# Sums of the feed-forward input and the gated biases made ahead of the expert steps, and a rebuilt ending

### What is the reference?

```python
# x: (4, 1024, 256); 16 experts, the best 4 per token; layernorm has no weights
x = x + layernorm(attention(layernorm(x)))
def ffn(x):                       # x is layernorm of the x above, M = 4096 tokens
    t = x * rsqrt(mean(x * x) + EPS) * norm_w
    G = softmax of the 4 largest of t @ gate_w.T + gate_b, 0 elsewhere     # M x 16
    h = t @ w1[e].T + b1[e]
    a, b = min(h[..., ::2], 7), clip(h[..., 1::2], -7, 7)
    y[e] = (a * sigmoid(1.702 * a) * (b + 1)) @ w2[e].T + b2[e]
    return x + sum over e of G[:, e] * y[e]
x = x + layernorm(ffn(layernorm(x)))
```

### What was edited?

The feed-forward input times its scale and the gates times `b2` are summed by VectorE, per batch, between the last batch's row stagings (`early_sums`), and SyncE stores these sums to the first array of results, which therefore isn't zeroed any more; the input's mean is left out, since it is the same for a whole row and the last layernorm takes it away. The gate columns and their splits, the transposes and bias matmuls move there too, and ScalarE and VectorE start the steps after the four stores. GpSimd clears a part of the split gates before the last batch's scatters. In the ending the 16 loads, each of half a batch of one array, are issued at once into buffers of their own; TensorE adds the two arrays in PSUM through an identity, 512 columns to a matmul; ScalarE scales straight into the output buffer, and VectorE and GpSimd share the addition of X. Moments, powers and scaling follow each other by half batches.

```diff
@@ -389,9 +403,8 @@
                 load_expert(r, r)
             sp.wait_ge(zeros_ready, 1)
-            for of in sums:
-                sp.dma_start(of.rearrange("(p n) d -> p n d", p=P),
-                             zero_rows[:, 0:D].unsqueeze(1).to_broadcast([P, N // P, D])).then_inc(sums_zeroed, 16)
+            sp.dma_start(sums[1].rearrange("(p n) d -> p n d", p=P),
...
@@ -407,6 +420,13 @@
             for n in range(P // E):
                 sp.dma_start(b2_f[n * E:(n + 1) * E, :], b2).then_inc(b2_loaded, 16)
+            def send_early(b):
+                sp.wait_ge(early_ready, TB * (b + 1))
+                sp.dma_start(sums_dram[0][b * P:(b + 1) * P, :], early[b % 2]).then_inc(early_sent[b % 2], 16)
+            for b in range(B - 1):
+                send_early(b)
             sp.wait_ge(tables_ready, 1)
             sp.wait_ge(pads_written, 16 * (E + 1))
...
+            sp.wait_ge(early_sent[0], 32)
             for c in range(RING):
                 load_tile(0, c)
+            send_early(B - 1)
             with sp.Fori(1, ROUNDS) as m:
                 for c in range(RING):
                     load_tile(m, c)
...
-                    load_results(b, n)
-            store(0, 0)
...
-            for n in range(2):
-                store(B - 1, n)
-            for n in range(2):
-                sp.wait_ge(out_stored[n], 16 * B)
+            def load_results(i, h):
+                of = slice(h % 2 * 2 * PAIR, (h % 2 + 1) * 2 * PAIR)
+                sp.dma_start(got[:, i, h * 2 * PAIR:(h + 1) * 2 * PAIR],
+                             sums_dram[i][h // 2 * P:(h // 2 + 1) * P, of]).then_inc(got_loaded[h], 16)
+            for i in range(2):
+                for c in range(i, RING, 2):
+                    sp.wait_ge(result_sent[c], 32 * ROUNDS)
+                load_results(i, 0)
+            for h in range(1, HALVES):
+                for i in range(2):
+                    load_results(i, h)
+            by_pool = 0
+            for h in range(HALVES):
+                by_pool += POOL_PAIRS[h]
+                of = slice(h % 2 * 2 * PAIR, (h % 2 + 1) * 2 * PAIR)
+                sp.wait_ge(finished_pool, by_pool)
+                wait(sp, finished_dve, 2 * (h + 1) - by_pool)
+                sp.dma_start(out_dram[h // 2 * P:(h // 2 + 1) * P, of],
+                             fin[:, h * 2 * PAIR:(h + 1) * 2 * PAIR]).then_inc(out_stored, 16)
+            sp.wait_ge(out_stored, 16 * HALVES)
         @block.gpsimd
         def _(pool):
             pool.memset(pow_half[:], -0.5).then_inc(consts, 1)
+            pool.memset(rsqrt_all[:], -0.5)
...
@@ -526,6 +535,10 @@
                     power(3 * i + 5, 1)
                 if last_batch:
                     scatter(i - 1, 1 - side, 7)
+                if not next_batch:
+                    ffn_rstds()
+                    pool.wait_ge(w_low, 3 * E)
+                    pool.memset(gate_quarters[:, :, 3, 1, :], 0.0).then_inc(gate_parts_zeroed, 1)
                 for j in range(2):
...
+            for i in range(2):
+                pool.wait_ge(early_sent[i], 32)
             for c in range(RING):
                 send(0, c)
             with pool.Fori(1, ROUNDS) as m:
                 for c in range(RING):
...
@@ -720,8 +725,16 @@
                 front(2 * k + 1, 1)
                 front(2 * k + 2, 0)
             front(B - 1, (B - 1) % 2, next_batch=False)
+            def gates_out(b):
+                act.wait_ge(gates_turned, b + 1)
+                wait(act, biases_summed, TB // 2 * b)
+                copy(gate_rows, bank[7][:, :].bitcast(BF16)).then_inc(gates_copied, 1)
             for j in range(2, TB):
                 high_rows(B - 1, (B - 1) % 2, j)
+                if j > 4:
+                    gates_out(j - 5)
+            gates_out(B - 1)
...
@@ -766,6 +779,8 @@
                     gelu(q - FIRST, c - FIRST)
             bias_out()
+            for i in range(2):
+                act.wait_ge(early_sent[i], 32)
             act.activation(square_out[0:1, 0, 0:1], square_out[0:1, 1, 0:1], ACT.Gelu_apprx_sigmoid)
             for c in range(RING):
...
-                    ffn_in(b, n)
-                    scale(b - 1, n)
-            for n in range(2):
-                scale(B - 1, n)
+            def scale(h):
+                act.wait_ge(ffn_scale_ready, h + 1)
+                for n in range(4 * h, 4 * h + 4):
+                    j = n % (2 * TB)
+                    act.activation(fin[:, n * D:(n + 1) * D], halves(n // 2 % 8)[n % 2], ACT.Identity,
+                                   scale=end_rstds[:, j:j + 1], bias=end_bias[:, j:j + 1]).then_inc(scaled, 1)
...
@@ -971,6 +963,27 @@
             pe.wait_ge(w_low, 3 * E)
+            def early_of(b):
+                pe.wait_ge(gate_parts_ready, b + 1)
+                for j in range(TB):
+                    tile = b * TB + j
+                    last = pe.transpose(bank[7][:, :].bitcast(BF16)[:, j * P:(j + 1) * P],
+                                        gate_parts[:, tile * P:(tile + 1) * P], ident_bf[:, :])
+                last.then_inc(gates_turned, 1)
+                if b == 0:
+                    pe.wait_ge(b2_ready, 1)
+                wait(pe, early_ready, TB * b)
+                pe.wait_ge(gates_copied, b + 1)
+                for j in range(TB):
+                    last = pe.matmul(halves(j // 2)[j % 2], gate_rows[:, j * P:(j + 1) * P], b2_parts, start=(j % 2 == 0),
+                                     stop=True, skip_group_check=True)
+                    if j % 2:
+                        last.then_inc(biases_summed, 1)
+            for b in range(B - 1):
+                early_of(b)
             pe.wait_ge(experts_ready, 1)
...
+            pe.wait_ge(early_ready, TB * B)
             pe.wait_ge(tables_ready, 1)
             pe.wait_ge(bias_cols_ready, 1)
...
+            def sum_results(p):
+                if p % 2 == 0:
+                    pe.wait_ge(got_loaded[p // 2], 32)
+                wait(pe, scaled, 2 * (p - 8) + 2)
+                for i in range(2):
+                    last = pe.matmul(bank[p % 8][:, :], ident[:, :], pair_of(got[:, i], p), start=(i == 0),
+                                     stop=(i == 1))
+                last.then_inc(delta_summed, 1)
+            for p in range(2 * HALVES):
+                sum_results(p)
...
@@ -1380,23 +1383,9 @@
             counts = bank[5][:, 0:E]
             no = step_no[:]
-            paddings()
-            last_side = (B - 1) % 2
-            stage_rows(B - 1, last_side, 2)
-            tiles_up_to = tile_sums()
-            stage_rows(B - 1, last_side, 3)
-            experts_ahead(tiles_up_to)
-            stage_rows(B - 1, last_side, 4)
-            step_experts()
-            stage_rows(B - 1, last_side, 5)
-            tiles_ahead(tiles_up_to)
-            stage_rows(B - 1, last_side, 6)
-            step_tiles()
-            stage_rows(B - 1, last_side, 7)
-            step_addresses()
...
+            def bias_split():
+                dve.wait_ge(b2_loaded, 16 * (P // E))
...
+            def early_sums(b):
+                if b == 0:
+                    dve.wait_ge(ffn_rstds_ready, 1)
+                wait(dve, early_sent[b % 2], 16 * (b // 2))
+                for j in range(TB):
+                    if j % 2 == 0:
+                        dve.wait_ge(biases_summed, TB // 2 * b + j // 2 + 1)
+                    tile = b * TB + j
+                    dve.scalar_tensor_tensor(out=early[b % 2][:, j * D:(j + 1) * D], in0=X[:, tile * D:(tile + 1) * D],
+                                             scalar=ffn_rstd[:, tile:tile + 1], in1=halves(j // 2)[j % 2], op0=ALU.mult,
+                                             op1=ALU.add).then_inc(early_ready, 1)
+            last_side = (B - 1) % 2
+            paddings()
+            tiles_up_to = tile_sums()
+            gate_columns(0)
+            gate_split(0)
+            stage_rows(B - 1, last_side, 2)
+            bias_split()
+            gate_columns(1)
+            stage_rows(B - 1, last_side, 3)
+            gate_split(1)
+            experts_ahead(tiles_up_to)
+            early_sums(0)
+            stage_rows(B - 1, last_side, 4)
+            step_experts()
+            gate_columns(2)
+            gate_split(2)
+            stage_rows(B - 1, last_side, 5)
+            tiles_ahead(tiles_up_to)
+            early_sums(1)
+            stage_rows(B - 1, last_side, 6)
+            step_tiles()
+            gate_columns(3)
+            gate_split(3)
+            stage_rows(B - 1, last_side, 7)
+            step_addresses()
+            early_sums(2)
+            early_sums(3)
             def low(q, c):
@@ -1460,6 +1504,8 @@
                     activate(q - FIRST, c - FIRST)
             dve.wait_ge(bias_cols_ready, 1)
+            for i in range(2):
+                dve.wait_ge(early_sent[i], 32)
             for c in range(RING):
                 step(0, c)
...
-            def end(b, n, finish_last=True):
```

(227 more changed lines are left out.)

7 lines of the change are left out of this document (5 added, 2 removed).

### What did one profiled run look like?

The page is one execution under the profiler, slowest core; times in us unless marked ns, Lnnn a source line. Parts: engine busy times, 40 slices in busy tenths (PEclk is TensorE's granted clock), DMA queues, the critical chain, the costliest instruction groups (busy, mean ns, idle before and its releaser), DMA issues.

```text
span 707.1 us, 16395 instructions
## 1 busy us (share of the span) xinstructions
PE 568.5 (80%) x4596; PEld 496.6 (70%) x4597; DVE 486.8 (69%) x1268; ACT 315.3 (45%) x749; POOL 435.6 (62%) x367
## 2 busy tenths in 40 slices
PE   2799598498557301699999999999999999995874
PEld 1688487387346201599999999999999999994653
DVE  6236958858756856677777777777777777776466
ACT  1245355364352201145555555554444444446464
POOL 2001266766767667376667777777777677766764
PEclk9999789699675555699999999999999999998797
DMA  7991352542542376456666677766666667701785
GB/s 242 326 309 33 116 158 94 174 177 76 184 157 89 132 241 209 121 88 109 111 119 111 117 117 113 122 112 109 112 112 111 112 111 115 117 15 27 242 262 186
DMA packets 81777, 98.76 MB, mean 140 GB/s; under 512 B 12720, under 2 KB 67392, under 8 KB 81744
## 3 DMA queue, kind: packets, MB, share of 16 engines
q1 hardware_dynamic: 52560, 64.63, 30.1%
q0 software_dynamic: 29184, 33.74, 27.4%
HBM read 47.54 MB, written 54.95 MB: 145 GB/s over the span
## 4 chain that ended last, share of the span: by engine, by line
PE 64%; DVE 14%; DMA 6%; issue 6%; POOL 5%; ACT 3%; SPq 2%; DVEq 0%; POOLq 0%; ACTq 0%
PE bank L1005 29%; PE bank L1031 15%; PE bank L993 5%; PE bank L878 4%; DMA W<-result_sums 3%; PE bank L835 3%; POOL expert_rows L511 3%; PE bank L844 2%; DVE W L1272 2%; DMA raw<-in_L_ffn_w 2%; PE bank L899 1%; POOL W L574 1%; DVE stage L1259 1%; ACT square_out L662 1%; PE bank L938 1%
## 5 line engine op out<-in xcount | busy, mean ns | idle before, releaser
L554 POOL DMA_INDIRECT result_sums<-wvo,area x160 | 247.1, 1545 | 112.0 <-ACT wvo L738 82.1
L1005 PE MATMUL bank<-area,W 128*128 128x256 f16 x1920 | 236.8, 274 | 2.3 <-DVE area L1432 2.3
L1005 PEld LDWEIGHTS bank<-area,W 128*128 x1920 | 185.1, 98 | 23.0 <-issue 2.5
L511 POOL DMA_INDIRECT expert_rows<-stage,row_i x128 | 125.3, 979 | 68.4 <-issue 38.8
L738 ACT ACTIVATE wvo<-bank,area 128x256 f32<-128x256 f32 x160 | 67.2, 471 | 172.0 <-PE bank L1031 172.0
L1031 PE MATMUL bank<-W,area 128*128 x960 | 117.9, 273 | 2.5 <-DVE area L1424 2.5
L1424 DVE SCALAR_TENSOR_TENSOR area<-area 128x512 f16<-128x512 f32 x80 | 55.4, 692 | 75.1 <-ACT area L745 59.5
L1031 PEld LDWEIGHTS bank<-W,area 128*128 128x128 f16 x960 | 93.8, 98 | 13.8 <-issue 3.0
L1442 DVE TENSOR_SCALAR area<-bank,wqk 128x256 f32<-128x256 f32 x160 | 70.0, 479 | 8.5 <-PE bank L1005 0.5
L754 ACT ACTIVATE area<-bank,wqk 128x256 f32<-128x256 f32 x160 | 67.1, 471 | 14.9 <-PE bank L1005 12.4
L494 POOL TENSOR_TENSOR rstd_both<-var_eps,pow_half 128x8 f32<-128x8 f32 (+1 forms) x21 | 30.5, 1451 | 69.2 <-DVE var_eps L1140 57.2
(11 more groups left out here) (167 smaller groups left out, 711.2 us busy)
## 6 DMA issues: line engine op xcount, KB each, us to landing
area<-expert_rows SPq DMA_DIRECT2D x80, 258.0 KB, 3.1
raw<-in_L_ffn_w SPq DMA_DIRECT2D x32, 256.0 KB, 3.5
result_sums<-zero_rows SPq DMA_DIRECT2D x2, 4096.0 KB, 20.9
W<-result_sums SPq DMA_DIRECT2D x32, 256.0 KB, 5.5
expert_rows<-zero_rows SPq DMA_DIRECT2D x17, 258.0 KB, 2.9
X<-in_L_attn_x SPq DMA_DIRECT2D x8, 512.0 KB, 5.3
raw<-in_L_ffn_w SPq DMA_DIRECT2D x32, 128.0 KB, 3.6
out<-W SPq DMA_DIRECT2D x8, 512.0 KB, 3.2
```

The source lines that it names most:

```text
L511: pool.indirect_dma_start(rows, bass.IndirectOffsetOnAxis(ap=row_i[:, side, j * TOP + k:j * TOP + k + 1], axis=0), stage[:, j % 2, k, :], ...
L554: pool.indirect_dma_start(sums[c % 2], bass.IndirectOffsetOnAxis(ap=tiles[:, c, r, TOKEN:TOKEN + 1].bitcast(U32), axis=0), y_t[:, c % 2, r ...
L1005: last = pe.matmul(to[:, f * T:(f + 1) * T], W[:, bass.ds(at + (w_part * W1PART + h * O + half * D + f * P), P)], utp[:, c % 2, (2 * u_par ...
```

### How fast was the old version?

| what | before |
|---|---|
| time, median of 3 runs (lowest to highest) | 710.79 us (709.17 to 712.95) |
| the profiled execution: its time, its span | 708.84 us, 707.1 us |
| busy in the span: TensorE, VectorE, GpSimd, ScalarE | 80%, 69%, 62%, 45% |
| moved by DMA | 98.76 MB, mean 140 GB/s |
| from 240 to 293 us: TensorE, VectorE, GpSimd busy | 8.35, 33.50, 38.19 us of 53 |
| from 656 us to the end: TensorE, VectorE, GpSimd busy | 36.59, 32.32, 31.05 us of 51.1 |

### What was predicted before the run?

The prediction took two stretches to matter, the gap before the expert steps (steps about 53 us later) and the ending (11 us less): 710.8 + 53 - 11 = 753 us, range 732 to 768.

### Did it help?

Run time went up by 6.7%.

The changed kernel takes 758.82 us (median of 4 runs, 754.05 to 759.64) against 709.98 us (4 runs, 708.44 to 712.95): ratio 1.0669, 95% interval 1.0611 to 1.0726, so 48.8 us slower. The profiled execution took 758.97 us over a span of 757.2 us. Nearly the same work is done in it; TensorE was busy for 569.1 us against 568.5, VectorE for 488.1 against 486.8.

What follows compares the result with a forecast made beforehand.

Steps and rivals of the forecast that it cites:

- VectorE would stand at the bias split until about 281 us: Before the expert steps: VectorE, there at about 254 us, waits for bias rows loaded behind 17 padding writes, until about 281.
- a padding loop that runs faster without the scatters beside it: SyncE's 17 padding writes before the steps, 28.57 us: if they run faster without scatters, some 3 us less delay.
- The chain behind the split: Before the steps: bias split, gate columns, splits, stagings, step tables, sums and waits in series, about 51 us, to 332 us.
- the wait for the bias matmuls: In the chain before the steps: waits for ScalarE's gate copies, which follow the scatters, estimated at 6 us.
- all sums on the path to the tile loads: Before the steps: 32 sums of 0.45 us, 14 us, counted in series ahead of the eight tile loads.
- From the last sum to the start of the steps: Eight tile loads, 8.37 us to issue, go ahead of the last early store; with landings about 13 us, to 345.
- a delay of 53 us: The expert steps start about 53 us later, with nothing changed inside them.
- The ending: After the last scatter: 51.1 us becomes about 40 without waiting for additions, beside 27 us of TensorE passes; 11 us less.
- The strongest way to the other side: Bias rows land early, new work hides in VectorE's idle time, only the shorter ending remains: about 700 us; faster 0.05.

### Why was the prediction right?

The main cause: the added work delays the start of the expert steps by 60 us (VectorE's first copy of the steps at 349.4 us instead of 289.4), against 10.5 us gained in the ending. Two orders of issue on SyncE make about half of the delay; the rest comes with VectorE's added work and the waits in it. In the changed kernel VectorE stands 25.6 us at the split of the second biases, since their loads are issued only behind 17 padding writes that take 28.56 us to issue; and the last early store, which must land before ScalarE and VectorE start the steps, is issued behind eight tile loads, 8.4 us late. With only the bias loads put ahead of the padding writes the kernel took 739.0 us instead of 758.8, with only the store put ahead of the tile loads 750.4 us, with both 725.7 us; the kernel before takes 710. In the profiles the start moved by 23.4, 8.65 and 31.9 us, so the two delays are in series on one chain. With the first two batches' sums also moved behind the last staging, the start moved by another 6.7 us (718.9 us), and 20.0 us were left against a kernel without early work. With all early work taken away (the input and the biases then miss in the result) and only the new ending kept, the kernel took 698.2 us: it is this work and its order that cost, not the ending or the steps.

Point by point:

- That VectorE would stand at the bias split until about 281 us, waiting for the bias rows, was right; it went on at 279.65 us. That a padding loop that runs faster without the scatters beside it might take 3 us off was wrong: it took 28.56 us although the scatters beside it stopped halfway, and 28.57 before. Each turn reads a row number and issues one write, one after the other on SyncE.
- The chain behind the split was put at 51 us and took 55.0 us (279.65 to 334.61), so it ended 2.6 us later than forecast. The mis-sized term is the wait for the bias matmuls, which come after gate copies that ScalarE makes only when an earlier tile's scatters have landed: 6 us was allowed, 12.1 us measured. The sums were a little cheaper than allowed, 12.9 us against 14. With the first two batches' sums moved behind the last staging, on top of both orders of issue, the time fell from 725.7 to 718.9 us (1.0228 and 1.0127 times the kernel before, each on its chip) and the steps started 6.7 us earlier, so the place of the sums cost too.
- The prediction put all sums on the path to the tile loads. In fact the loads were released by the landing of the last scatters at about 334.1 us, 0.5 us before the last sum ended, so the last two batches' sums ran beside these scatters. Both paths ended nearly together, so the length came out all the same; that was luck.
- From the last sum to the start of the steps 13 us was allowed, with the eight tile loads ahead of the store; it was 14.8 us, of which 5.78 us passed from the store's issue until it had landed.
- The 3 us not gained in the padding loop, the 2.6 us of the chain behind the split and the 1.8 us at its end make the 7 us by which a delay of 53 us was too small.
- The ending was put at 11 us less and gave 10.5, but partly by luck. The prediction let the loads and stores set its length, at about 40 us, beside 27 us of TensorE. The loads did go out without waiting for additions (all 16 within 11.7 us of the last scatter's issue; before, the last four only from 40.5 us on), but the chain runs through TensorE: 7.3 us from the last scatter's issue to the first matmul, 30.0 us of identity matmuls without a gap, and 11.7 us of moments, scaling and storing behind them. The 27 us were at full clock; after 10.4 us of idle TensorE the granted clock was 0.50, the lower of its two levels, from 715.57 to 720 us, and 1.00 from 722 us.
- The strongest way to the other side was that the bias rows land early and the new work hides in VectorE's idle time, at about 700 us. With the bias rows early the kernel still took 739 us. Before, VectorE waited only 13.8 us in all between the stagings; what was put there takes about 33 us of VectorE's time (sums 12.9, four gate columns 9.8, four splits 7.6, bias split 3.0), of which 6.4 us, half of the sums, stands behind the last staging.
- What the prediction left out: the old place of the gate columns and the bias split had next to nothing to give. The kernel before opened the steps 1.4 us after its first tile was transposed, and with all this work gone (the kernel of 698.2 us) the steps started at 289.8 us, no earlier than its 289.4.

The Trainium skill ("DMA: Bandwidth & Descriptors", section "Issuing engines are not separate DMA queues") says that issuing from several engines saves only the sequencer's time to initiate a DMA, "which is usually small relative to the DMA itself". This trace shows the exception: each padding write landed in 2.6 us at the median, yet issuing 17 of them kept SyncE from anything else for 28.56 us. VectorE stood 25.6 us for the bias rows behind them, and with those rows issued first the time fell by 19.8 us. No run here issued the padding writes from another engine.

### What carries over to other kernels?

Before moving work into an engine's idle time, follow what that work waits for back through the program order of the engine that issues it: a load that is ready by its semaphores still stands behind every issue ahead of it, and a loop of register-addressed DMAs is a long block. A wait placed between items of a pipeline (here the stagings that feed the scatters) also holds up the items behind it; moving two such pieces behind the last item gave 6.7 us here. When a large piece is moved, compare what the new place has to spare (13.8 us) with what is put there (about 33 us), and ask what else ends at the old place: there the first tile, transposed 1.4 us before VectorE was done, left no more than that to save.

### What did the runs show of the hardware that was not expected?

In the padding loop, issuing a DMA whose address comes from a register cost far more than its own 0.38 us: a turn took (28.56 - 0.38) / 16 = 1.76 us. The chain of waits of the changed kernel shows two turns, each the read of the row number (L415) and the issue (L416); the short pieces between them are left out:

```profile
246.33 0.60 SPq L415
247.42 0.39 SPq L416
248.19 0.52 SPq L415
249.17 0.38 SPq L416
```

The eight loads of the bias rows, with fixed addresses and outside of a loop, took 3.91 us to issue, about 0.5 us each. The eight tile loads, with addresses from a register but outside of a loop, took 8.39 us, with 1.15 us from one issue to the next. In the changed kernel GpSimd's power of 32 columns took 5.46 us, where 4 columns took 1.0 to 1.5 us in the ending; it cost nothing there, since GpSimd then waited another 1.85 us for the weight split. The padding loop took longer in the three kernels where the bias rows were loaded first, 32.6 to 33.2 us against 28.4 to 28.7 in the other four; the cause stays open.
